# Optional 128-row blocks of a two-expert-per-token layer with the weights moving, and the order of loads and adds around them

### Which function is being tuned?

```python
dispatched = xr[dispatch_mask.reshape(-1) % S].reshape(E, C, d)   # rows sent to each expert
h = jax.nn.relu(jnp.einsum('ecd,edf->ecf', dispatched, w1))       # w1: 512 x 2048
expert_out = jnp.einsum('ecf,efd->ecd', h, w2)                    # w2: 2048 x 512
out = jnp.einsum('ks,ksm->sm', combine_weights, rerouted)         # gate, and add two rows per token
x = x + out
```

### Which lines change?

An optional block now keeps its rows in place as the stationary operand and lets the weights move, 512 hidden columns at a time: 48 matmuls of 512 columns up, ScalarE's relu of the rows, 16 transposes back to columns, a cut into high and low parts, and 48 matmuls down. The first `up` of the next tile is put before the last quarter of the last block's `down`. Both row tests stand ahead of the blocks, the one for two blocks first, so that an expert without a block is reached over two false tests. Tile 1's rows are queued behind five weight pieces in place of eight. The four adds of a tile each have a semaphore and no longer wait for one another; they wait for the adds of the tile before.

```diff
--- before.py
+++ after.py
...
+        hrow = [sb(f"hrow{i}", [P, D])[:] for i in range(2)]
+        ehh = [xhi[0][:, 2 + i, :] for i in range(2)]
+        ehl = [xlo[0][:, i, :] for i in range(2)]
...
+        def end_bank(n, q):
+            return ps_h[(NF * n + NF + 1 + q % 2) % 3]
...
             tile_in(0)
-            weights(0, range(NRAW, 8))
+            weights(0, range(NRAW, NRAW + 2))
             tile_in(1)
+            weights(0, range(NRAW + 2, 8))
             end_in(0)
...
             def add(n):
                 pool.wait_ge(ids_kept, n + 1)
                 for b in range(TB):
+                    if n >= 1:
+                        pool.wait_ge(y_added[b], 16 * n)
+                if n % 2 == 0 and n >= 2:
+                    pool.wait_ge(ey_added[0], 16 * (n // 2))
+                    pool.wait_ge(ey_added[1], 16 * (n // 2))
+                for b in range(TB):
                     pool.wait_ge(y_ready, TB * n + b + 1)
                     nc.gpsimd.indirect_dma_start(
                         out=out_rows[:, :], in_=y[b][:], in_offset=None,
                         out_offset=bass.IndirectOffsetOnAxis(ap=ids[n % 3][:, b:b + 1].bitcast(U32), axis=0),
-                        bounds_check=S - 1, oob_is_err=False, compute_op=ALU.add).then_inc(y_added, 16)
-                    pool.wait_ge(y_added, 16 * (TB * n + b + 1))
+                        bounds_check=S - 1, oob_is_err=False, compute_op=ALU.add).then_inc(y_added[b], 16)
 
             def add_end(e, half):
                 pool.wait_ge(end_ids_kept, e + 1)
                 pool.wait_ge(ey_ready[half], e + 1)
+                if half == 0:
+                    for b in range(TB):
+                        pool.wait_ge(y_added[b], 16 * (2 * e + 1))
+                else:
+                    pool.wait_ge(ey_added[0], 16 * (e + 1))
                 nc.gpsimd.indirect_dma_start(
                     out=out_rows[:, :], in_=y_end[:], in_offset=None,
                     out_offset=bass.IndirectOffsetOnAxis(ap=end_ids[e % 2][:, half:half + 1].bitcast(U32), axis=0),
                     bounds_check=S - 1, oob_is_err=False, compute_op=ALU.add).then_inc(ey_added[half], 16)
-                pool.wait_ge(ey_added[half], 16 * (e + 1))
...
+            def end_rows(e, half, q):
+                act.wait_ge(eu_done[half], NC4 * e + q + 1)
+                if q >= 2:
+                    act.wait_ge(et_done[half], NC4 * e + q - 1)
+                elif half:
+                    act.wait_ge(et_done[0], NC4 * e + q + 3)
+                nc.scalar.activation(hrow[q % 2], end_bank(2 * e, q)[:], ACT.Relu).then_inc(eu_saved[half], 1)
+
+            def end_cols(e, half, q):
+                act.wait_ge(et_done[half], NC4 * e + q + 1)
+                if q >= 2:
+                    act.wait_ge(ed_done[half], NC4 * e + q - 1)
+                elif half:
+                    act.wait_ge(ed_done[0], NC4 * e + q + 3)
+                nc.scalar.activation(ehh[q % 2], ps_x[:], ACT.Copy).then_inc(ehh_ready[half], 1)
+
+            def end_block(e, half):
+                if half:
+                    end_high(e, 1)
+                for q in range(NC4):
+                    end_rows(e, half, q)
+                    if q:
+                        end_cols(e, half, q - 1)
+                end_cols(e, half, NC4 - 1)
...
-                        with act.If(rows > 2 * T):
-                            relu_end(e, 0)
-                            with act.If(rows > 2 * T + P):
-                                end_high(e, 1)
-                                relu_end(e, 1)
+                        with act.If(rows > 2 * T + P):
+                            end_block(e, 0)
+                            end_block(e, 1)
+                        with act.Else():
+                            with act.If(rows > 2 * T):
+                                end_block(e, 0)
+                                end_skipped(e, 1)
                             with act.Else():
-                                skipped(act, ehi_ready[1], e, 1)
-                                skipped(act, ehh_ready[1], NF * e, NF)
-                        with act.Else():
-                            skipped(act, ehh_ready[0], NF * e, NF)
-                            skipped(act, ehi_ready[1], e, 1)
-                            skipped(act, ehh_ready[1], NF * e, NF)
+                                end_skipped(e, 0)
+                                end_skipped(e, 1)
 
...
+            def end_cols(e, half):
+                for q in range(NC4):
+                    dve.wait_ge(ehh_ready[half], NC4 * e + q + 1)
+                    nc.vector.tensor_tensor(ehl[q % 2], ps_x[:], ehh[q % 2].bitcast(F32), ALU.subtract
+                                            ).then_inc(eh_ready[half], 1)
...
+                        with dve.If(rows > 2 * T + P):
                             y_out(n)
+                            end_cols(e, 0)
                             y_out_end(e, 0)
+                            end_low(e, 1)
+                            end_cols(e, 1)
+                            low(n + 1, 0)
+                            y_out_end(e, 1)
+                        with dve.Else():
+                            with dve.If(rows > 2 * T):
+                                y_out(n)
+                                end_cols(e, 0)
+                                end_skipped(e, 1)
+                                low(n + 1, 0)
+                                y_out_end(e, 0)
                             with dve.Else():
+                                end_skipped(e, 0)
+                                end_skipped(e, 1)
+                                low(n + 1, 0)
+                                y_out(n)
...
-            def up_end(e, half, f):
-                fs = slice(P * f, P * f + P)
-                if f == 0:
+            def end_up(e, half, q):
+                if q == 0:
                     pe.wait_ge(elo_ready[half], e + 1)
-                if f >= 3:
-                    pe.wait_ge(eh_ready[half], NF * e + f - 2)
-                to = ps_h[f % 3][:, 0:P]
+                if q >= 2:
+                    pe.wait_ge(eu_saved[half], NC4 * e + q - 1)
+                elif half:
+                    pe.wait_ge(eu_saved[0], NC4 * e + q + 3)
+                to = end_bank(2 * e, q)[:]
+                fs = slice(D * q, D * q + D)
                 for c in range(NC4):
-                    nc.tensor.matmul(to, w1hi[:, c, fs], ehi[:, c, :], start=(c == 0), stop=False)
-                    nc.tensor.matmul(to, w1hi[:, c, fs], elo[:, c, :], start=False, stop=False)
-                    done = nc.tensor.matmul(to, w1lo[:, c, fs], ehi[:, c, :], start=False, stop=(c == NC4 - 1))
-                done.then_inc(eh_done[half], 1)
-
-            def down_end(e, half, f):
-                pe.wait_ge(eh_ready[half], NF * e + f + 1)
-                if f == 0:
+                    nc.tensor.matmul(to, ehi[:, c, :], w1hi[:, c, fs], start=(c == 0), stop=False)
+                    nc.tensor.matmul(to, elo[:, c, :], w1hi[:, c, fs], start=False, stop=False)
+                    done = nc.tensor.matmul(to, ehi[:, c, :], w1lo[:, c, fs], start=False, stop=(c == NC4 - 1))
+                done.then_inc(eu_done[half], 1)
+
+            def end_over(e, half, q):
+                pe.wait_ge(eu_saved[half], NC4 * e + q + 1)
+                if q:
+                    pe.wait_ge(eh_ready[half], NC4 * e + q)
+                else:
+                    pe.wait_ge(elo_ready[half], e + 1)
+                for f in range(NC4):
+                    done = nc.tensor.transpose(ps_x[:, P * f:P * f + P], hrow[q % 2][:, P * f:P * f + P], ident[:])
+                done.then_inc(et_done[half], 1)
+
+            def end_down(e, half, q):
+                pe.wait_ge(eh_ready[half], NC4 * e + q + 1)
+                if q == 0:
                     pe.wait_ge(y_ready, TB * (2 * e) + half + 1)
-                nc.tensor.matmul(ps_y[half][:], hhi[f % 2][:, 0:P], w2hi[:, f, :], start=(f == 0), stop=False)
-                nc.tensor.matmul(ps_y[half][:], hhi[f % 2][:, 0:P], w2lo[:, f, :], start=False, stop=False)
-                done = nc.tensor.matmul(ps_y[half][:], hlo[f % 2][:, 0:P], w2hi[:, f, :], start=False, stop=(f == NF - 1))
-                if f == NF - 1:
-                    done.then_inc(ey_done[half], 1)
-
-            def end_tile(e, half):
-                for f in range(NF):
-                    up_end(e, half, f)
-                    if f:
-                        down_end(e, half, f - 1)
-                down_end(e, half, NF - 1)
+                for i in range(NC4):
+                    f = NC4 * q + i
+                    fs = slice(P * i, P * i + P)
+                    nc.tensor.matmul(ps_y[half][:], ehh[q % 2][:, fs], w2hi[:, f, :], start=(f == 0), stop=False)
+                    nc.tensor.matmul(ps_y[half][:], ehh[q % 2][:, fs], w2lo[:, f, :], start=False, stop=False)
```

(109 more changed lines are left out.)

### What does the profiler show before the change?

The page is one execution under the profiler, slowest core; times in us unless marked ns, Lnnn a source line. Parts: engine busy times, 40 slices in busy tenths (PEclk is TensorE's granted clock), DMA queues, the critical chain, the costliest instruction groups (busy, mean ns, idle before and its releaser), DMA issues. The chain is left out here.

```text
span 2343.8 us, 28393 instructions
## 1 busy us (share of the span) xinstructions
PE 2215.7 (95%) x10962; PEld 1606.1 (69%) x10962; DVE 925.3 (39%) x1816; ACT 733.1 (31%) x1276; POOL 472.9 (20%) x595
## 2 busy tenths in 40 slices
PE   3899999999974999999999999999999999999995
PEld 1445555555533888888888888888888788888874
DVE  5577877777732323113313312412321231241111
ACT  1566666666641222112212212211211221221110
POOL 3134443434232010210111021021021002100101
PEclk9999999999976999999999999999999999999998
DMA  8977887788434234212413412322321141231101
GB/s 129 144 165 158 184 161 178 166 172 165 107 103 145 89 75 126 58 19 64 126 32 73 127 37 55 123 58 51 122 45 37 56 127 36 55 113 14 19 3 18
DMA packets 141210, 218.63 MB, mean 93 GB/s; under 512 B 25167, under 2 KB 57943, under 8 KB 141016
## 3 DMA queue, kind: packets, MB, share of 16 engines
q1 hardware_dynamic: 110752, 174.78, 31.2%
q0 software_dynamic: 22240, 37.92, 8.1%
q10 hardware_dynamic: 8064, 3.82, 0.9%
HBM read 113.93 MB, written 68.29 MB: 78 GB/s over the span
## 5 line engine op out<-in xcount | busy, mean ns | idle before, releaser
L1107 DVE SCALAR_TENSOR_TENSOR hlo<-ps_h,hhi 128x512 fp32r<-128x512 f32 x256 | 177.2, 692 | 1050.2 <-ACT hhi L1034 1030.1
L1034 ACT ACTIVATE hhi<-ps_h 128x512 fp32r<-128x512 f32 x256 | 153.6, 600 | 1161.5 <-PE ps_h L1232 1128.4
L1230 PE MATMUL ps_h<-xhi,w1hi 128*128 128x512 f32 x1024 | 407.4, 398 | 11.2 <-PEq L908 9.4
L1249 PE MATMUL ps_y<-w2hi,hhi 128*128 128x512 f32 x1024 | 409.9, 400 | 0.0
L1231 PE MATMUL ps_h<-xlo,w1hi 128*128 128x512 f32 x1024 | 407.0, 397 | 0.0
L1232 PE MATMUL ps_h<-xhi,w1lo 128*128 128x512 f32 x1024 | 406.9, 397 | 0.0
L1250 PE MATMUL ps_y<-w2lo,hhi 128*128 128x512 f32 x1024 | 404.7, 395 | 0.0
L1251 PE MATMUL ps_y<-w2hi,hlo 128*128 128x512 f32 x1024 | 404.6, 395 | 0.0
L533 DVE TENSOR_REDUCE nmax<-ps_s 128x1 f32<-128x512 f32 x512 | 338.1, 683 | 146.1 <-PE ps_s L730 139.5
L394 ACT ACTIVATE probs<-ps_t 128x512 f32<-128x512 f32 x512 | 280.3, 599 | 200.0 <-PE ps_t L740 135.9
L730 PE MATMUL ps_s<-kst,qst 96*128 96x512 f32 x512 | 234.7, 467 | 44.3 <-DMA qst<-qlo 38.0
(11 more groups left out here) (150 smaller groups left out, 2004.6 us busy)
## 6 DMA issues: line engine op xcount, KB each, us to landing
raw<-in_L_ffn_w SPq DMA_DIRECT2D x128, 512.0 KB, 4.1
xin<-dispatched SPq DMA_DIRECT2D x64, 264.0 KB, 4.0
kst<-khi SPq DMA_DIRECT2D x64, 256.0 KB
qst<-qhi SPq DMA_DIRECT2D x64, 256.0 KB
xt<-in_x SPq DMA_DIRECT2D x32, 256.0 KB, 3.3
ct<-in_ctx SPq DMA_DIRECT2D x32, 256.0 KB, 3.0
kst<-klo SPq DMA_DIRECT2D x32, 256.0 KB
qst<-qlo SPq DMA_DIRECT2D x32, 256.0 KB
```

Source lines behind the costliest of these rows:

```text
L1034: nc.scalar.activation(hhi[k % 2][:], ps_h[k % 3][:], ACT.Relu).then_inc(hhi_ready, 1)
L1107: nc.vector.scalar_tensor_tensor(hlo[k % 2][:], ps_h[k % 3][:], 0.0, hhi[k % 2][:].bitcast(F32), ALU.max, ALU.subtract).then_inc(h_ready, 1)
L1230: nc.tensor.matmul(to, w1hi[:, c, fs], xhi[n % 2][:, c, :], start=(c == 0), stop=False)
L1249: nc.tensor.matmul(ps_y[b][:], hhi[k % 2][:, bs], w2hi[:, f, :], start=(f == 0), stop=False)
```

### How fast was the old version?

| what | value |
|---|---|
| median of three runs | 2341.15 us |
| the profiled execution's own time, and its span | 2345.55 us, 2343.8 us |
| TensorE matmul busy | 2215.7 us (95% of the span) |
| ScalarE, VectorE, GpSimd busy | 733.1, 925.3, 472.9 us |
| up matmuls of the optional blocks (L1263 to L1265) | 3 x 192, of 64 for each block and line: three blocks ran, each in an expert of its own |
| down matmuls of the optional blocks (L1272 to L1274) | 3 x 48 |
| issue of an add by GpSimd (L976), mean | 1665 ns, x64 |
| transposes of 128x128 (L1206), and the blocks' up matmuls, mean of one | 275 ns, and 263 to 275 ns |
| granted TensorE clock, 1018 to 1038, 1038 to 1058, 1058 to 1066 us | 1.00, 0.91, 1.00 |
| granted TensorE clock, 722 to 762, 762 to 822 us | 0.73, 1.00 |

### Faster or slower?

New time over old: 0.9843, so faster.

The kernel after took 2304.78 us, the median of four runs (2304.11 to 2306.15), beside 2340.98 us before (2339.9 to 2345.08): a ratio of 0.9843, 95% interval 0.9826 to 0.986, or 36.2 us less. The profiled executions have spans of 2343.8 us before and 2302.6 us after. Of their 41.2 us, 2.9 us lie ahead of the expert stage, which the change doesn't touch: the first transpose of that stage started at 725.03 us before and at 722.15 us after.

What follows compares the result with a forecast made beforehand. TensorE was taken to bound the kernel from 725 us on, so terms add: 24 + 12 - 5 + 11 + 10 = 52 us less, 2289 us, with 2277 to 2304 us for 8 in 10.

Steps and rivals of the forecast that it cites:

- The failing step: Row tests, five experts without a block: two jumps instead of one, charged 1 us each, 5 us in all.
- two jumps over skipped code: Behind each old block: the forecast's explanation of TensorE's idle of about 3.1 us on its own sequencer.
- The blocks: Optional blocks on TensorE: about 25 us each instead of 32.9, 8 us less; 24 us for the three that ran.
- The exit of the blocks: Behind each block: most of 3.1 us idle and 1.8 us slow clock goes, 3 x 4, 12 us.
- Tile 1's rows and the adds: Rows: 9.3 us wait and about 1.8 us slow clock go, 11 us; last adds in flight together: 10 us.
- The way to a slower end: Every column handoff exposed, both tests 5 us in all eight experts, adds gaining nothing: 2355 us; slower given 0.02.
- the gains, forecast as 57 us: Terms before the 5 us charge: blocks 24, block exits 12, tile 1's rows 11, last adds 10 us.

### Why was the prediction wrong?

Forecast were 2289 us, measured 2304.8. The main cause of the gain is the optional blocks. With the weights moving and 512 columns to a matmul, each of the three that ran takes 24.1 us of TensorE instead of 32.9, and about 3.1 us of idle behind each, with the slow clock that followed, is gone: 26.4 and 15.9 us by the traces. New loads and adds bring 23.5 us more. The main cause of the miss is the order of the row tests: in the five experts without a block it costs 20.0 us of idle TensorE and 8.2 us of slow clock, 28 us by the traces, where 5 us were charged. With the tests nested again on TensorE alone, and nothing else changed, the kernel took 2282.5 us instead of 2304.8.

- The failing step was "the five experts without a block now take two jumps instead of one ... I charge 1 us each, 5 us". Measured: 3.3 to 5.4 us each, 4.0 on average, and then the clock fell behind four of the five. Two things were wrong. The first branch had shown no wait before (0.2 us at one place) because 2.8 us of queued matmuls nearly covered it, not because it was cheap; with that cover used up, a second one is exposed. This reading rests on the kernel with a single far branch there, which keeps 0.25 to 0.67 us of idle, and on its instruction packets, one fewer at four of the places and two fewer at the fifth. And a slow clock was counted behind the old idle stretches but not behind the new ones. The trace of the kernel before already had the price: 3.1 us idle behind each old block, with one far branch there.
- That step also put the old 3.1 us down to "two jumps over skipped code". One of these was far (over the 244 matmuls of the second block) and one short. With a second branch over only four instructions added to the nested tests, the kernel took 2284.6 against 2282.5 us with overlapping ranges, so a short one costs little or nothing. Five extra far branches at the old price of 3.1 us and about 1.8 us of clock would have been 25 us.
- The blocks: 24 us were forecast for three. Measured 3 x (32.9 - 24.1) = 26 us. The step was right; the 16 transposes took about 1.4 us and not the 2.5 estimated.
- The exit of the blocks: 12 us were forecast, as "most" of the idle time and slow clock, because the next tile's first group is queued ahead of the exit. All of it went: 9.4 us of idle and 6.5 us of clock, 16 us. But that group isn't needed for it. With only the order of TensorE's tests changed in the kernel before, and no group put ahead, the three stretches went too, since the far branch then lies ahead of the block; 2.0 us of idle came there instead. So the new order of the tests, for which only a charge was forecast, made this gain too. With nested tests, where no far branch lies behind a block either, blocks and exits together were worth 35.4 us against 36 forecast.
- Tile 1's rows and the adds: 11 and 10 us were forecast. Put alone into the kernel before, they brought 23.5 us. The adds are 10.4 us of that by the two traces: GpSimd issues them 1.85 us apart and not the 2.3 estimated, which makes 11.5 us for three spacings, but the end of the span comes 9.2 us after the last issue starts where it was 8.1 us. The wait of 9.3 us for the rows went whole, with 2.7 us of slow clock.
- The way to a slower end did not happen: TensorE never waited for a column handoff inside a block.

So the gains, forecast as 57 us, came out at 58 or 59 us by the medians (2341.0 and 2341.5 before, 2282.5 us with the tests nested), and the charge against them was short by 17 to 23 us. By the medians the order of the tests costs 22.3 us, by the traces 28 us. Of these 28 us the kernel with nested tests keeps 2.75 us of idle, and in its profiled execution the expert stage started 1.3 us later and at a clock of 0.50 over 728 to 732 us, where the kernel after had 1.00; both are spread between executions.

The terms of the two profiled executions close: 26.4 us for the blocks, 15.9 for the exits, 12.0 for tile 1's rows and 10.4 for the adds, less 19.8 and 8.2 us for the order of the tests, make 36.7 us. Another 4.7 us (an earlier start of the expert stage by 2.9 us, and 1.8 us less slow clock at its start, from 730 us before) has nothing to do with the change. Together this is 41.4 us of the 41.2 between the spans, and those 4.7 us account for the spans differing by more than the medians, 36.2 us.

### What carries over to other kernels?

Count the far branches (here those over 136 matmuls and more) on the path of the engine that bounds the kernel, for the case that is common at run time, and put the common case behind at most one of them with enough work queued ahead. A cost that shows no wait today may be just covered: before adding a second one, ask how much cover is left, and find its price at a place where it isn't covered. Where a wait of several us is added to an engine that never idles, add the slow clock that may follow. And when a cost goes, ask which of the changed things removed it: here the new place of the far branch alone was enough.

### What did the runs show of the hardware?

A second far branch, over 136 matmuls and transposes, added 2.7 to 5.1 us of idle TensorE at each of five places (3.3 to 5.4 us with it, 0.25 to 0.67 us without). At four of them the trace has one more instruction packet of 16 KB, 3.0 to 3.5 us from the one before, and at the fifth two more, while the DMA engines were almost idle. A second branch over four instructions added 0.15 us on average, within the spread between the places.

An idle stretch does not always slow the clock. Behind 3.44 us of idle (at 819.7 us) the granted clock stayed at 1.00, the 2.4 GHz level; behind 3.31 us (at 1589.6 us) it was 0.57 over the next 4 us, mostly the 1.2 GHz level, with dense matmuls before both. At the fifth place, 5.37 us, it fell while TensorE still stood. With the tests nested, idle stretches of 0.25 to 0.67 us never moved it.

Indirect adds in flight together follow each other at 1.85 us, GpSimd's 1.54 us for each and 0.30 us between, and the last 7.7 us (2294.9 to 2302.6) are landing and the end of the program.
